# One core, eight residual layers: batch 0 gets loads of its own, context squares and adapter mixing move, and the three-part split of the context moves to TensorE

## The edit

The loads of `x` and of the context are cut into batch 0 and the rest, and the loads are reordered; `wq` and `wk` are issued by ScalarE. Only the context of batch 0 is turned ahead of `project(0)`; the rest is turned between the raw scores of batch 0. VectorE squares the context (`sqc`) after the norms of the later batches, and its squares' sums (`norms`) and the turn of `weff` go behind the second half of `weigh(0)`. The constants of the code stage move to just ahead of the recurrence. GpSimd's memsets start once the weights are repeated, before the scales of batches 1 to 3. The `c3` split leaves GpSimd: ScalarE copies to bf16, and TensorE subtracts the parts in float32 accumulation, early in the recurrence.

```diff
...
-            sp.dma_start(x[:], xin).then_inc(s["ld_x"], 16)
-            sp.dma_start(cx[:], cin).then_inc(s["ld_cx"], 16)
+            sp.dma_start(x[:, 0:T], xin[:, 0:T]).then_inc(s["ld_x"], 16)
+            sp.dma_start(cx[:, 0:T], cin[:, 0:T]).then_inc(s["ld_c0"], 16)
+            sp.dma_start(spl[:], a["t_split"]).then_inc(s["ld_q0"], 16)
+            sp.dma_start(wv[:], a["L0_xattn_W_v"]).then_inc(s["ld_w0"], 16)
+            sp.dma_start(idsb[:], a["L0_ffn_ids"][None, :]).then_inc(s["ld_ids"], 16)
+            sp.dma_start(cx[:, T:], cin[:, T:]).then_inc(s["ld_cx"], 16)
             sp.dma_start(cxr[:], a["ctx_back"].rearrange("b p d -> p b d")).then_inc(s["ld_cx"], 16)
...
-            rstds(0)
-            pool.memset(yzd[:], 0.0).then_inc(s["padded"], 1)
+            inv_std(0, 0)
+            pool.wait_ge(s["ln_y"], 1)
+            pool.wait_ge(s["cst_v"], 1)
             pool.memset(Dun[:, 0:LAGMAX, :], BIG).then_inc(s["padded"], 1)
             pool.memset(Dun[:, LAGMAX + H:ROWS, :], 0.0).then_inc(s["padded"], 1)
+            pool.memset(sc[:], 0.0).then_inc(s["padded"], 1)
+            pool.iota(ioti[:], pattern=[[1, S + 1]], base=-1, channel_multiplier=0).then_inc(s["cst"], 1)
+            pool.iota(thri[:], pattern=[[1, 17]], base=1, channel_multiplier=0).then_inc(s["cst"], 1)
+            pool.iota(modi[:], pattern=[[1, 9], [8, 7]], base=-8, channel_multiplier=0).then_inc(s["cst"], 1)
+            pool.memset(yzd[:], 0.0).then_inc(s["padded"], 1)
+            for b in range(1, B):
+                inv_std(0, b)
...
             pool.wait_ge(s["ld_lane"], 112)
             pool.tensor_copy(Dun[:, LAGMAX:LAGMAX + H, 0], lane0[:, 0:1].broadcast_to([P, H])).then_inc(s["padded"], 1)
-            pool.memset(sc[:], 0.0).then_inc(s["padded"], 1)
-            pool.wait_ge(s["ld_cx"], 32)
-            halves = (cx[:].rearrange("p (b t) d -> p b t d", t=T)[:, :, 0, :], cxr[:])
-            for k in range(T):
-                own(pool.tensor_copy(c3[:, 0, k], halves[k]))
-            own.settle()
-            for k in range(T):
-                own(pool.tensor_tensor(crem[:, k], halves[k], c3[:, 0, k], ALU.subtract))
-            own.settle()
-            own(pool.tensor_copy(c3[:, 1], crem))
-            own.settle()
-            own(pool.tensor_tensor(crem, crem, c3[:, 1], ALU.subtract))
-            own.settle()
-            pool.tensor_copy(c3[:, 2], crem).then_inc(s["c3_s"], 1)
...
+            def turn_context(n):
+                if n < 3:
+                    bank, c = ((5, 0), (5, S), (4, S))[n]
+                    for t in range(T):
+                        mm = pe.transpose(PS[:, bank, c + t * P:c + (t + 1) * P], cx[:, (n + 1) * T + t, :], ident[:])
+                else:
+                    for b in range(B):
+                        mm = pe.transpose(PS[:, 6, b * H:(b + 1) * H], cxr[:, b, :], ident[:])
+                mm.then_inc(s["cxT_p"], 1)
...
+            pe.wait_ge(s["ld_c0"], 16)
+            for t in range(T):
+                mm = pe.transpose(PS[:, 4, t * P:(t + 1) * P], cx[:, t, :], ident[:])
             mm.then_inc(s["cxT_p"], 1)
             ln_T(0, 0)
             pe.wait_ge(s["cst_v"], 1)
-            pe.wait_ge(s["ld_w0"], 112)
-            pe.wait_ge(s["cxT_s"], 3)
+            pe.wait_ge(s["cxT_s"], 1)
...
             project(0)
-            norms()
             for b in range(B):
                 pe.wait_ge(s["q0_s"], NJ * (b + 1))
                 for n in range(8):
+                    if b == 0 and 2 <= n < 5:
+                        if n == 2:
+                            pe.wait_ge(s["ld_cx"], 32)
+                            turn_context(0)
+                        turn_context(n - 1)
...
                     adapt(b - 1)
-                else:
-                    pe.wait_ge(s["weff_s"], 1)
-                    pe.transpose(PS[:, 6, 0:P], weff[:], ident[:]).then_inc(s["weffT_p"], 1)
...
-                    pe.wait_ge(s["weffT_s"], 1)
+                    norms()
+                    pe.wait_ge(s["weff_s"], 1)
+                    pe.transpose(PS[:, 6, S:S + P], weff[:], ident[:]).then_inc(s["weffT_p"], 1)
...
+            pe.wait_ge(s["w3T_s"], 1)
+            pe.wait_ge(s["cst_v"], 3)
+            for part in range(2):
+                for k in range(T):
+                    bank = PS[:, 4 + k, :].rearrange("p (b d) -> p b d", b=B)
+                    pe.wait_ge(s["c3_s"], T * part + k + 1)
+                    pe.matmul(bank, ident[:], halves[k], start=True, stop=False)
+                    for n in range(part + 1):
+                        mm = pe.matmul(bank, minusb[:], c3[:, n, k], start=False, stop=(n == part))
+                    mm.then_inc(s["c3_p"], 1)
...
+            act.dma_start(wq[:], a["L0_xattn_W_q"]).then_inc(s["ld_q0"], 16)
+            act.dma_start(wk[:], a["L0_xattn_W_k"]).then_inc(s["ld_q0"], 16)
+            act.wait_ge(s["cxT_p"], 1)
+            copy(cxT[:, 0, :], PS[:, 4, 0:S]).then_inc(s["cxT_s"], 1)
...
+            for part in range(3):
+                for k in range(T):
+                    if part:
+                        act.wait_ge(s["c3_p"], T * (part - 1) + k + 1)
+                        src = PS[:, 4 + k, :].rearrange("p (b d) -> p b d", b=B)
+                    else:
+                        src = halves[k]
+                    copy(c3[:, part, k], src).then_inc(s["c3_s"], 1)
...
-            norm(0, 0)
-            v.wait_ge(s["cxT_s"], 3)
-            own(v.tensor_tensor(sqc[:, 0], cxT[:, :, 0:H], cxT[:, :, 0:H], ALU.mult))
-            v.tensor_tensor(sqc[:, 1], cxrT[:], cxrT[:], ALU.mult).then_inc(s["sqc_s"], 1)
-            v.wait_ge(s["ld_w0"], 112)
+            v.wait_ge(s["ld_q0"], 48)
             for dst, src in ((wqp, wq), (wkp, wk)):
                 for j in range(NJ):
                     own(v.tensor_copy(dst[:, j, :].rearrange("p (i n d) -> p i n d", i=NI, n=4),
                                       src[:, j * NI * HD:(j + 1) * NI * HD].rearrange("p (i d) -> p i d", i=NI)
                                       .unsqueeze(2).broadcast_to([P, NI, 4, HD])))
-            own(v.tensor_copy(sel[:], selc[:].unsqueeze(2).broadcast_to([P, NJ, P])))
+                if dst is wqp:
+                    norm(0, 0)
...
+                    if b == 0 and j == 0:
+                        v.wait_ge(s["ld_w0"], 64)
+                        v.tensor_copy(sel[:], selc[:].unsqueeze(2).broadcast_to([P, NJ, P])).then_inc(s["sel_s"], 1)
...
+                    v.wait_ge(s["cxT_s"], 4)
+                    own(v.tensor_tensor(sqc[:, 0], cxT[:, :, 0:H], cxT[:, :, 0:H], ALU.mult))
+                    v.tensor_tensor(sqc[:, 1], cxrT[:], cxrT[:], ALU.mult).then_inc(s["sqc_s"], 1)
...
+            v.wait_ge(s["cst"], 7)
+            own(v.tensor_scalar(minus[:], ident[:], -1.0, None, ALU.mult))
+            own(v.tensor_scalar(twob[:], ident[:], -2.0, None, ALU.mult))
+            own.settle()
+            v.tensor_copy(identb[:], ident[:]).then_inc(s["cst_v"], 1)
+            v.tensor_scalar(minusb[:], ident[:], -1.0, None, ALU.mult).then_inc(s["cst_v"], 1)
+            v.tensor_copy(iot[:], ioti[:]).then_inc(s["cst_v"], 1)
+            v.tensor_copy(thr[:], thri[:]).then_inc(s["cst_v"], 1)
+            v.tensor_copy(modt[:].rearrange("p a b -> p (a b)"), modi[:]).then_inc(s["cst_v"], 1)
+            v.wait_ge(s["cst_v"], 6)
...
```

More of the change, by code:

```diff
@@ L155, in build @@
         identb = sb("identb", [P, P], BF16); twob = sb("twob", [P, P], BF16)
-        minus = sb("minus", [P, P])
+        minus = sb("minus", [P, P]); minusb = sb("minusb", [P, P], BF16)
         ones = sb("ones", [P, P])
@@ L214, in build @@
         sqc = Y[:, 0:ND * B * H].rearrange("p (k b s) -> p k b s", k=ND, b=B)
-        crem = Y[:, B * S:2 * B * S].rearrange("p (k b d) -> p k b d", k=T, b=B)
         dsum = Y[:].rearrange("p (c s) -> p c s", c=W)
@@ L277, in build @@
         dD = nc.dram_tensor("dD", (P, ROWS * W1C), F32, kind="Internal").ap()
-        names = """ln_mv ln_rstd ln_y ln_T ln_yT ld_x ld_cx ld_w0 ld_gate ld_ids ld_ads ld_mix ld_moe ld_l2 ld_l3 ld_tab cst cst_v ld_lane
+        names = """ln_mv ln_rstd ln_y ln_T ln_yT ld_x ld_x1 ld_c0 ld_cx ld_q0 ld_w0 ld_gate ld_ids ld_ads ld_mix ld_moe ld_l2 ld_l3 ld_tab cst cst_v sel_s ld_lane
             own_dve own_dp own_pool lg_s gates padded
@@ L284, in build @@
             bb_s sqc_s aa_p aa_s dist_p bbk_s dsq d_s d_w d_w2 d_pad d_r0 d_r1 d_r2 df_p rl_s sg_s cd_p codes codes_e cl_r clT_p ct_s cs_r
-            last_s last_r mv_s xn_p V_s dV_p g_s g_r e_s e_p vr_s vr_p hl_s lo_s p_s ex_p x2 c3_s
+            last_s last_r mv_s xn_p V_s dV_p g_s g_r e_s e_p vr_s vr_p hl_s lo_s p_s ex_p x2 c3_p c3_s
             b1_s wt_s wtT_p wtT_s b2_p b2_s mm1_p mm1_s mm2_p mm2_s x3
@@ L325, in span @@
             return slice(min(b for _, b in g) * T, (max(b for _, b in g) + 1) * T)
+        halves = (cx[:].rearrange("p (b t) d -> p b t d", t=T)[:, :, 0, :], cxr[:])
         @block.sync
@@ L331, in _ @@
```

(77 more changed lines are left out.)

## The computation

```python
x = x + jnp.tanh(g_xattn[0]) * _L0_xattn_ref(_layernorm(x, axis=-1), ctx_1024, L0_xattn_W_q, L0_xattn_W_k, L0_xattn_W_v, L0_xattn_W_o, L0_xattn_b_o)
x = x + jnp.tanh(g_ffn[0]) * _L0_ffn_ref(_layernorm(x, axis=-1), L0_ffn_W, L0_ffn_b, L0_ffn_ids, L0_ffn_weights)
x = x + jnp.tanh(g_xattn[1]) * _L1_xattn_ref(ctx_1024, _layernorm(x, axis=-1))
...
# _L0_xattn_ref
Q = (decoder_input @ W_q).reshape(B, Sd, HEADS, HEAD_DIM)
K = (encoder_output @ W_k).reshape(B, Se, HEADS, HEAD_DIM)
V = (encoder_output @ W_v).reshape(B, Se, HEADS, HEAD_DIM)
scores = jnp.einsum('bqhd,bkhd->bhqk', Q, K) / jnp.sqrt(jnp.float32(HEAD_DIM))
attn = jax.nn.softmax(scores, axis=-1)
out = jnp.einsum('bhqk,bkhd->bqhd', attn, V).reshape(B, Sd, E)
return out @ W_o + b_o
...
# _L0_ffn_ref
out = jnp.einsum('k,kod,bsd->bso', weights, W[ids], x)
...
# _L1_xattn_ref, _align_one
D = _pairwise_euclidean(small, large)   # sqrt(max(aa + bb - 2 ab, 0)), small is the context
R = _dtw_cost(D)                        # r = d_ij + min(up, left, diag)
i_idx, j_idx, valid = _backtrack(R, T_small, T_large)
expanded = jnp.zeros((T_large, d), dtype=small.dtype).at[j_idx].add(small[i_idx])
```

## Baseline

| what | measured |
|---|---|
| median of three runs | 517.77 us (517.16 to 521.16) |
| profiled execution | 518.05 us, span 516.2 us |
| TensorE busy | 384.6 us, 75% |
| VectorE busy | 370.4 us, 72% |
| ScalarE busy | 170.2 us, 33% |
| GpSimd busy | 46.5 us, 9% |
| chain that ended last | TensorE 49%, VectorE 38%, ScalarE 4%, DMA 3% |
| 44 to 52 us: busy | VectorE 7.64 us, GpSimd 6.70 us, TensorE 0.36 us |
| 180 to 255 us: busy | VectorE 63.51 us, TensorE 42.23 us, ScalarE 21.65 us |

### Its profile

How to read it: one execution, slowest core, us unless ns; L and a number is a source line. 1 busy time by engine, 2 the same in 40 slices (tenths; PEclk the granted TensorE clock), 3 DMA queues, 4 the chain that set the end, 5 groups by cost and what they waited for, 6 DMA issues and landing times.

```text
span 516.2 us, 7733 instructions
## 1 busy us (share of the span) xinstructions
PE 384.6 (75%) x2678; PEld 301.5 (58%) x2679; DVE 370.4 (72%) x1494; ACT 170.2 (33%) x332; POOL 46.5 (9%) x70
## 2 busy tenths in 40 slices
PE   2663879879788634566645639999999998459997
PEld 2541646546457523334532237989889897458886
DVE  2689672887713449999967975738889779988961
ACT  2242335163251251222317024453555352011141
POOL 2029000000000000000000001520010000101110
PEclk9956857759559775555667678999999999859999
DMA  5151000000008223000021000000000000000001
GB/s 138 31 181 42 1 1 0 2 1 1 1 0 258 71 108 86 1 1 1 16 56 14 5 0 2 2 0 1 1 1 2 1 1 1 0 2 0 1 11 30
DMA packets 14806, 13.85 MB, mean 27 GB/s; under 512 B 2666, under 2 KB 11440, under 8 KB 14768
## 3 DMA queue, kind: packets, MB, share of 16 engines
q1 hardware_dynamic: 13928, 12.83, 8.4%
q10 hardware_dynamic: 840, 0.53, 0.6%
HBM read 10.07 MB, written 2.16 MB: 24 GB/s over the span
## 4 chain that ended last, share of the span: by engine, by line
PE 49%; DVE 38%; ACT 4%; issue 4%; DMA 3%; ACTq 1%; POOL 0%; SPq 0%; DVEq 0%
PE PS L841 11%; PE PS L829 11%; DVE Z L1507 5%; DVE Z L1349 4%; DVE Z L1501 4%; DVE Z L1499 3%; ACT big L1105 3%; PE PS L568 3%; PE PS L895 2%; PE PS L634 2%; DVE y L1298 2%; PE PS L946 2%; DVE weff L1453 1%; DVE junk L1591 1%; DVE qk L1418 1%
## 5 line engine op out<-in xcount | busy, mean ns | idle before, releaser
L1237 ACT ACTIVATE Z<-PS,b1c 128x256 f32<-128x256 f32 x128 | 53.7, 471 | 49.5 <-PE PS L829 48.8
L841 PE MATMUL PS<-big,Z 128*128 128x128 f32 x512 | 62.7, 276 | 0.0
L829 PE MATMUL PS<-yT,big 128*128 128x256 f32 x256 | 61.0, 381 | 1.9 <-ACT yT L1037 1.9
L841 PEld LDWEIGHTS PS<-big,Z 128*128 128x128 f32 x512 | 61.1, 192 | 1.7
L829 PEld LDWEIGHTS PS<-yT,big 128*128 128x128 f32 x256 | 46.2, 190 | 7.9 <-ACT yT L1037 2.8
L1304 DVE SCALAR_TENSOR_TENSOR x<-PS,gate,x 128x256 f32<-128x256 f32 x24 | 11.6, 482 | 44.2 <-PE PS L600 25.1
L1037 ACT ACTIVATE Z<-PS 128x512 fp32r<-128x512 f32 (+3 forms) x36 | 18.5, 526 | 74.3 <-PE PS L541 40.2
L1349 DVE TENSOR_REDUCE Z<-PS 128x4 f32<-128x1024 f32 x32 | 37.9, 1217 | 5.6 <-PE PS L534 5.4
L444 POOL TENSOR_TENSOR rstd<-veps,halfc 128x2 f32<-128x2 f32 x16 | 11.1, 695 | 301.2 <-DVE veps L1290 301.2
L1507 DVE TENSOR_TENSOR_SCAN Z<-Z,Dw 128x17 f32<-128x17 f32 x158 | 30.6, 194 | 6.4 <-DMA Dw<-dD 6.4
L1298 DVE TENSOR_SCALAR y<-x,mv,rstd 128x128 f32<-128x128 f32 x64 | 24.4, 492 | 10.7 <-POOL rstd L444 9.7
(11 more groups left out here) (307 smaller groups left out, 802.4 us busy)
## 6 DMA issues: line engine op xcount, KB each, us to landing
big<-in_L_ffn_W SPq DMA_DIRECT2D x1, 2048.0 KB
dD<-Dun SPq DMA_DIRECT2D x1, 816.0 KB, 3.8
Dw<-dD SPq DMA_DIRECT2D x1, 663.0 KB
x<-in_x SPq DMA_DIRECT2D x1, 512.0 KB, 4.2
cx<-in_ctx SPq DMA_DIRECT2D x1, 512.0 KB, 5.5
ads<-in_L_ffn_W SPq DMA_DIRECT2D x8, 64.0 KB
We<-in_L_ffn_We SPq DMA_DIRECT2D x1, 512.0 KB
f<-in_L_ffn_w SPq DMA_DIRECT2D x2, 256.0 KB
```

The lines of the kernel that those rows point to most:

```text
L829: mm = pe.matmul(PS[:, 2 + 2 * (n % 2) + c // 2, (c % 2) * S:(c % 2 + 1) * S], w1[:, e, c * P:(c + 1) * P], yT[:, b, :], start=True, stop= ...
L841: mm = pe.matmul(PS[:, 6 + n % 2, t * D:(t + 1) * D], hT[:, CH * (n % 2) + c, t * P:(t + 1) * P], w2[:, e, c, :], start=(c == 0), stop=(c ...
L1237: last = act.activation(hT[:, CH * (n % 2) + c, :], PS[:, 2 + 2 * (n % 2) + c // 2, (c % 2) * S:(c % 2 + 1) * S], ACT.Relu, bias=b1c[:, e ...
```

## On the chip

The edit saved 3.0% of the run time.

| | before | changed |
|---|---|---|
| median | 518.03 us (517.16 to 521.16, 4 runs) | 503.86 us (499.4 to 505.56, 4 runs) |
| ratio | | 0.9703, 95% interval 0.9628 to 0.9777 |
| profiled execution | 518.05 us, span 516.2 | 503.65 us, span 501.7 |
| first projection, batch 0 | 13.98 us | 7.25 us |
| first raw score, batch 0 | 21.66 us | 14.82 us |

The kernel is 14.2 us faster by the medians. A ratio and its interval come from the fast runs alone, so it need not equal the quotient of the medians, which are over all runs.

A forecast was written before the change was run, and what follows sets the result against it. The prediction took two stretches of the chain of waits to bound the kernel: the start and TensorE's idling before batch 1's projections. 5.5 + 6.9 = 12.4 us off 517.8 gave 505.4 us, range 502 to 510.

The forecast's parts named there:

- The wait: Ahead of batch 1's projections: TensorE's 8.24 us idling for the adapter mixing goes, net 6.9 us gained.
- The sums of the squares and the turn: Ahead of batch 1's scores: the moved sums and turn of weff, 0.65 and 0.48 us, cost about 1 us.
- the clock: Projections of batch 1: they run at a lower TensorE clock, costing 0.3 us.
- The start: Up to batch 0's first projection: loads about 5 us shorter, projection near 7.5 instead of 13.98; 6.5 us gained, 5.5 net.
- the give-back at the start: Batch 0: memsets beside VectorE's first work, above all the cast of sel, and turns between raw scores cost 1 us.
- The recurrence: Recurrence: the new split hides there; the moved constants (1 us) fit into the scan's 6.4 us of waiting for Dw.
- The feared way to a slower kernel: Memsets eat the start's 5.5 us and the split delays codes some 8 us: about 519 us; no separate chance given.

## Afterwards

### Why the prediction was right, and where its terms were off

**The main cause.** The 14.2 us went in two places. At the start, batch 0 no longer waits until the context of all four batches is loaded, turned, copied and squared: its first projection and its first exponential come 6.7 and 6.8 us earlier. Ahead of the projections of batch 1, TensorE no longer waits 8.24 us for the adapter mixing: from the first exponential of batch 0 to that of batch 1 takes 31.7 us instead of 39.6. With GpSimd's split, the turn of weff and the place of GpSimd's memsets (behind the scales of all batches) put back, TensorE waited 7.47 us and that stretch took 39.5 us again. That kernel took 511.66 us against 518.01, and what is left to it is mostly the new start.

**The wait: right.** The forecast said that this wait goes, net 6.9 us. It went, and the stretch became 7.8 us shorter. The wait had two conditions, and the change removes both: the mixing was stretched by GpSimd's work beside it, and the turn of its result stood ahead of the projections. With the turn alone put back the kernel took 504.12 us and TensorE did not wait, since the mixing ends at 36.0 us and the half of `weigh(0)` beside it at 37.1. With GpSimd's split alone put back the projections again started on time, the raw scores behind them came 1.6 us late, and the kernel took 505.73 us. Only with both back did TensorE wait for the turn, 4.83 us, and the kernel took 510.38 us. The forecast did not say that shortening the mixing alone is enough, nor that moving the turn alone nearly is. The sums of the squares and the turn, charged with about 1 us where they now stand, took 0.70 us.

**Mis-sized: the clock.** The forecast charged 0.3 us for slower projections of batch 1. They got faster: granted clock 0.87 instead of 0.65, 4.7 us instead of 6.1. In the kernel before the first five of their eight matmuls took 0.85 us each and the last two 0.43; in the changed kernel all from the third on took 0.43. The idling ahead of them fits as the cause in all six traces. Where TensorE came to them from work (the changed kernel, the turn alone back, the split alone back) the clock was 0.87, 0.89 and 1.00; behind 8.24, 4.83 and 7.47 us of idling (the kernel before, both back, both and the memsets back) it was 0.65, 0.55 and 0.67. Part was given back: from the first raw score of batch 1 to its first exponential took 14.80 us instead of 13.83, at a clock of 0.64 instead of 0.74.

**The start: sum near, reason partly wrong.** The forecast put the first projection at 7.5 us (measured 7.25), with loads 5 us shorter and the other steps as before. That does not add up: 13.98 less 5 is 8.98, and the other 1.5 us had no source, so that the sum came near was in part luck. TensorE could take up the context of batch 0 only 3.8 us earlier (at 3.91 instead of 7.70 us), and the other steps were not as before: the turns, copies and squares of the other three batches left the path. What now sets the first projection is not the context but x: it was there at 3.50 us instead of 4.95, and its layer norm, turn and copy took the 3.75 us up to 7.25. With the split loads kept but the turns, copies and squares of the whole context put back ahead, the first projection started at 13.11 us, hardly before the old 13.98, as that work needs the whole context, which still landed at 7.51. With the new order kept but the loads whole, it started at 10.57. It takes both.

**Mis-sized: the give-back at the start.** The forecast took off 1 us for memsets beside VectorE and for turning the rest of the context between raw scores. The cast of `sel` did grow from 0.42 to 1.68 us, and with the memsets moved away `qk` of batch 0 was done 0.4 us earlier. But the lead was 6.73 us at the first projection, 6.84 at the first raw score and 6.83 at the first exponential, so on balance nothing was lost, to the memsets or to the turns between the raw scores.

**The recurrence: right.** The split and the constants cost nothing there: the scan's wait for Dw shrank from 6.4 to 5.6 us, and from the first to the last scan takes 68.8 us in both kernels.

The sum of 12.4 us was thus 1.8 us short of the measured 14.2, mostly by the give-back that did not come and the projections that got faster. The interval of the ratio, 11.5 to 19.3 us, holds both sums; it is the traces that show the terms apart (6.8 us at the start where the forecast had 5.5, 7.8 in the stretch where it had 6.9). The feared way to a slower kernel, memsets that stretch batch 0's VectorE work and a split that delays the codes, did not come about.

### What to carry to other kernels

When an engine waits for a side computation, look for both ways out: shorten the computation by moving what runs beside it, or move the point of use behind work that is ready. Either alone may do nearly all, and then the second brings little more: here the shorter mixing was enough, and the moved point of use nearly so. Splitting a load pays only if the work on the rest leaves the path too (13.11 us against 7.25), and a tiny table that gates the first step should not be issued behind big transfers.

### What the runs showed of the hardware

GpSimd stretches some VectorE operations beside it, and others not. Beside the memset of yzd, the cast of `sel` (one input, in SBUF) took 1.68 us against 0.42 alone and ended 0.3 us after the memset. The two `qk` steps ahead of it, with one input in SBUF and one in PSUM, ran beside the same memset and took 0.87 us together, as in the kernel before, where no memset ran. A mixing step, with two inputs in SBUF, took 0.35 us alone and, in the kernel before, 0.59 to 2.17 us beside the split, which reads SBUF; the step of 2.17 us ran beside a subtraction of the split of 2.12 us.

The Trainium skill's page "SBUF — State Buffer", section "SBUF: two separate sides", describes an exclusive lock on a port pair that VectorE and GpSimd share, held for a whole instruction; VectorE needs it in a two-port mode, or with two SBUF inputs against a GpSimd operation that reads SBUF. The numbers of the paragraph above agree with it, though no run here shows in which mode the cast of `sel` ran.

The other surprise was a transfer of 12 bytes per partition: with the loads whole, `spl`, issued behind 1.25 MB of x and context, landed 4.93 us after its issue began (2.5 us in the changed kernel, behind 0.25 MB), and it, not the context, then set the start.
